# Edge tiles of 127 rows in place of 128 in a graph-layer kernel

## The diff under test

A tile holds 127 edges, a group 14 x 127 = 1778, and 200,000 edges take 113 groups where they took 112 (of 1792). Every edge-stage instruction that had 128 edges on partitions, or 256 on the free axis, has 127 or 254. The feature load of a group is two DMAs, of partitions 0 to 111 and of 112 to 126, where it was one; the features' semaphore counts 32 where it counted 16. `LAG` goes from 15 to 17, and the unrolled and looped parts of the edge stage are laid out anew. The cut diff (array shapes and slices that only follow are left out where marked):

```diff
--- before.py
+++ after.py
@@ -47,7 +47,8 @@
 
 
     TG = 14
-    GE = TG * L
+    ET = L - 1
+    GE = TG * ET
     NG = -(-E // GE)
     TAIL0 = E - GE
     OVER = NG * GE - E
@@ -61,8 +62,9 @@
     GOVER = NE * L - E
     OUTSIDE = -1000.0
     UNROLL = 2 * PAIRS
-
-    LAG = 15
+    MOST = 112
+
+    LAG = 17
     AHEAD = 2
     NSTEP = NTR + LAG + 2
     NZ = max(NT + 1, NG + 4)
@@ -166,10 +168,10 @@
         hTw = sb("hTw", [L, 2, L])
         Qhi = sb("Qhi", [L, 2, HID], f32r)
         Qlo = sb("Qlo", [L, 2, HID], f32r)
-        ehi = sb("ehi", [L, 2, 2 * L], f32r)
-        elo = sb("elo", [L, 2, 2 * L], f32r)
-        dist = sb("dist", [L, 2, 2 * L])
-        ohT = sb("ohT", [L, 2, 2, L], f32r)
+        ehi = sb("ehi", [L, 2, 2 * ET], f32r)
+        elo = sb("elo", [L, 2, 2 * ET], f32r)
+        dist = sb("dist", [L, 2, 2 * ET])
+        ohT = sb("ohT", [L, 2, 2, ET], f32r)
         oh = sb("oh", [L, 2, 2, L], f32r)
         hhi = sb("hhi", [L, 2, 2, AW], f32r)
         hlo = sb("hlo", [L, 2, 2, AW], f32r)
@@ -292,8 +294,8 @@
             return (a, a + max(0, b - a) // unroll * unroll)
 
 
-        GROUP_LOOPS = [rounded(4, LAG + 2, 4), rounded(LAG + 5, NG - 1, 4)]
-        EDGE_LOOPS = [rounded(4 * PAIRS, (LAG + 2) * PAIRS, UNROLL), rounded((LAG + 5) * PAIRS, (NG - 1) * PAIRS, UNROLL)]
+        GROUP_LOOPS = [rounded(4, LAG + 2, 4), rounded(LAG + 5, NG - 3, 4)]
+        EDGE_LOOPS = [rounded(4 * PAIRS, (LAG + 2) * PAIRS, UNROLL), rounded((LAG + 5) * PAIRS, (LAG + 5 + (NG - 3 - LAG - 5) // 4 * 4) * PAIRS, UNROLL)]
 
         def apart(eng):
 
@@ -361,19 +363,19 @@
                         sp.wait_ge(s.row_ok, 1)
                         sp.dma_start(local_row_dram, local_row[0:NG, :]).then_inc(s.local_st, 16)
 
-                def edge_slice(g, size):
+                def edge_slice(g, size, at=0):
 
                     if g.turn is None:
-                        e0 = TAIL0 if g.k == NG - 1 else g.k * GE
+                        e0 = (TAIL0 if g.k == NG - 1 else g.k * GE) + at
                         return slice(e0, e0 + size)
                     assert g.last < NG - 1
-                    return bass.ds(g.i * GE, size)
+                    return bass.ds(g.i * GE + at, size)
 
                 def load_idx(g):
                     if g.least(4):
                         sp.wait_ge(s.pre_ok, PAIRS * (g.i - 3))
                         apart(sp)
-                    sp.dma_start(idx[:, g.k % 4, :], src[edge_slice(g, GE)].rearrange("(p t) -> p t", t=TG)).then_inc(idx_sem[g.k % 4], 16)
+                    sp.dma_start(idx[0:ET, g.k % 4, :], src[edge_slice(g, GE)].rearrange("(p t) -> p t", t=TG)).then_inc(idx_sem[g.k % 4], 16)
 
                 load_idx(Step(0))
                 load_idx(Step(1))
@@ -397,11 +399,12 @@
                     if g.least(2):
                         sp.wait_ge(s.eT_ps, PAIRS * (g.i - 1))
                         apart(sp)
-                    sp.dma_start(e_in[:, b, :, :], edge_attr[edge_slice(g, GE), :].rearrange("(p t) d -> p t d", t=TG)).then_inc(e_sem[b], 16)
+                    sp.dma_start(e_in[0:MOST, b, :, :], edge_attr[edge_slice(g, MOST * TG), :].rearrange("(p t) d -> p t d", t=TG)).then_inc(e_sem[b], 16)
+                    sp.dma_start(e_in[MOST:ET, b, :, :], edge_attr[edge_slice(g, (ET - MOST) * TG, MOST * TG), :].rearrange("(p t) d -> p t d", t=TG)).then_inc(e_sem[b], 16)
                     if g.least(2):
                         sp.wait_ge(s.oh_ok, PAIRS * (g.i - 1))
                         apart(sp)
-                    sp.dma_start(col[:, b, :], local_dram[bass.ds(g.i, 1), :].rearrange("o (p t) -> (o p) t", t=TG)).then_inc(col_sem[b], 16)
+                    sp.dma_start(col[0:ET, b, :], local_dram[bass.ds(g.i, 1), :].rearrange("o (p t) -> (o p) t", t=TG)).then_inc(col_sem[b], 16)
 
                 def zero_tile(t):
                     sp.dma_start(sums_dram[t.span(L), :], zeros[:, :]).then_inc(zero_sem[t.k % 4], 16)
@@ -567,8 +570,8 @@
                                 apart(pool)
                             for t in (2 * u, 2 * u + 1):
                                 nc.gpsimd.indirect_dma_start(
-                                    out=P_in[:, b, t, :], out_offset=None, in_=P_dram[:, :],
-                                    in_offset=bass.IndirectOffsetOnAxis(ap=idx[:, g.k % 4, t:t + 1], axis=0)
+                                    out=P_in[0:ET, b, t, :], out_offset=None, in_=P_dram[:, :],
+                                    in_offset=bass.IndirectOffsetOnAxis(ap=idx[0:ET, g.k % 4, t:t + 1], axis=0)
                                 ).then_inc(gathered[b][u], 16)
 
                     run(pool, NG, gather, 4, [rounded(4, NG, 4)])
@@ -664,7 +667,7 @@
                         act.wait_ge(row_sem[g.k % 2], 16 * g.uses(2))
                     if u.least(2):
                         act.wait_ge(s.ohT_ok, u.i - 1)
-                    nc.scalar.activation(dist[:, u.k % 2, :], row[:, g.k % 2, 2 * L * at:2 * L * (at + 1)],
+                    nc.scalar.activation(dist[:, u.k % 2, :], row[:, g.k % 2, 2 * ET * at:2 * ET * (at + 1)],
                                          ACT.Abs, bias=minus_part[:, 0:1]).then_inc(s.dist_ok, 1)
 
                 def node_slot(at, t):
@@ -694,13 +697,13 @@
                         act.wait_ge(s.eT_ps, u.i + 1)
                         if u.least(2):
                             act.wait_ge(s.pre_ps, u.i - 1)
-                        nc.scalar.copy(ehi[:, u.k % 2, :], eT_bank[u.k % 2][:, 0:2 * L]).then_inc(s.ehi_ok, 1)
+                        nc.scalar.copy(ehi[:, u.k % 2, :], eT_bank[u.k % 2][:, 0:2 * ET]).then_inc(s.ehi_ok, 1)
                     v = u.back(2)
                     if v.within(NU):
                         act.wait_ge(s.pre_ok, v.i + 1)
                         if v.least(2):
                             act.wait_ge(s.sums_ps, v.i - 1)
-                        nc.scalar.activation(hhi[:, v.k % 2, :, 0:HID], pre[:, v.k % 2, :, :], ACT.Relu).then_inc(s.hi_ok, 1)
+                        nc.scalar.activation(hhi[0:ET, v.k % 2, :, 0:HID], pre[0:ET, v.k % 2, :, :], ACT.Relu).then_inc(s.hi_ok, 1)
                     if u.within(NU):
 
                         act.wait_ge(s.dist_ok, u.i + 1)
@@ -775,7 +778,7 @@
 
                 def turn_rows():
                     dve.wait_ge(s.tail_masked, 1)
-                    nc.vector.tensor_copy(local_row[0:NG, :].rearrange("g (t p) -> g p t", p=L),
+                    nc.vector.tensor_copy(local_row[0:NG, :].rearrange("g (t p) -> g p t", p=ET),
                                           local[0:NG, :].rearrange("g (p t) -> g p t", t=TG)).then_inc(s.row_ok, 1)
                     dve.wait_ge(s.flag_ps, 1)
                     nc.vector.tensor_copy(flag[:, :], node_bank[1][:, 0:1]).then_inc(s.flag_ok, 1)
@@ -894,8 +897,8 @@
                         dve.wait_ge(gathered[g.k % 2][at], 32 * g.uses(2))
                         if v.least(2):
                             dve.wait_ge(s.lo_ok, v.i - 1)
-                        nc.vector.tensor_tensor(pre[:, b, :, :], pre_bank[b][:, :].rearrange("p (t c) -> p t c", t=2),
-                                                P_in[:, g.k % 2, 2 * at:2 * at + 2, :], ALU.add).then_inc(s.pre_ok, 1)
+                        nc.vector.tensor_tensor(pre[0:ET, b, :, :], pre_bank[b][0:ET, :].rearrange("p (t c) -> p t c", t=2),
+                                                P_in[0:ET, g.k % 2, 2 * at:2 * at + 2, :], ALU.add).then_inc(s.pre_ok, 1)
                     g, at = u.group(PAIRS), u.k % PAIRS
                     if at == 1 and g.back(LAG + 3).within(NTR):
                         finish_tile(g.back(LAG + 3))
@@ -908,14 +911,14 @@
                         dve.wait_ge(s.hi_ok, w.i + 1)
                         if w.least(2):
                             dve.wait_ge(s.sums_ps, w.i - 1)
-                        nc.vector.scalar_tensor_tensor(hlo[:, b, :, 0:HID], pre[:, b, :, :], 0.0,
-                                                       hhi[:, b, :, 0:HID].bitcast(f32), ALU.max, ALU.subtract).then_inc(s.lo_ok, 1)
+                        nc.vector.scalar_tensor_tensor(hlo[0:ET, b, :, 0:HID], pre[0:ET, b, :, :], 0.0,
+                                                       hhi[0:ET, b, :, 0:HID].bitcast(f32), ALU.max, ALU.subtract).then_inc(s.lo_ok, 1)
                     if u.within(NU):
 
                         dve.wait_ge(s.ehi_ok, u.i + 1)
                         if u.least(2):
                             dve.wait_ge(s.pre_ps, u.i - 1)
-                        nc.vector.tensor_tensor(elo[:, u.k % 2, :], eT_bank[u.k % 2][:, 0:2 * L], ehi[:, u.k % 2, :].bitcast(f32),
+                        nc.vector.tensor_tensor(elo[:, u.k % 2, :], eT_bank[u.k % 2][:, 0:2 * ET], ehi[:, u.k % 2, :].bitcast(f32),
                                                 ALU.subtract).then_inc(s.elo_ok, 1)
                     if v.within(NU):
                         g, at = v.group(PAIRS), v.k % PAIRS
@@ -923,8 +926,8 @@
```

(16 more changed lines are left out.)

## The computation

```python
h = relu(layernorm(x))                              # (12500, 128)
rel_inputs  = concat([h[senders], h[receivers], relations], -1)   # (200000, 384)
rel_effects = relu(rel_inputs @ re_w1 + re_b1) @ re_w2 + re_b2    # hidden 256, out 128
agg_effects = segment_sum(rel_effects, receivers, 12500)
updated     = relu(concat([h, agg_effects], -1) @ ea_w1 + ea_b1) @ ea_w2 + ea_b2
out         = x + updated
# called with relations=edge_attr_128, senders=src, receivers=dst (dst is sorted)
```

## Baseline

| | value |
|---|---|
| time, median of two runs | 2198.32 us |
| the profiled execution's span | 2198.8 us |
| TensorE matmul busy | 1901.7 us (86%) |
| TensorE weight load busy | 1834.9 us (83%) |
| VectorE (DVE) busy | 1737.5 us (79%) |
| GpSimd (POOL) busy | 1613.0 us (73%) |
| ScalarE (ACT) busy | 1534.3 us (70%) |
| chain that ended last, by engine | PE 35%, SyncE queue 24%, DMA 14%, issue 12%, POOL 8%, DVE 6% |
| DMA | 462.80 MB, 257429 packets, mean 210 GB/s |
| HBM | 397.39 MB read, 50.83 MB written |

### One profiled run, no edit

One profiled execution on the slowest core, in us unless ns is written; L12 is line 12 of the kernel. 1 busy time (PEld: TensorE's weight loads), 2 busy tenths in 40 slices (PEclk: granted clock), 3 DMA queues, 4 the chain that ended last, 5 costly groups with the idle time before them and its releaser, 6 DMA issues.

```text
span 2198.8 us, 59224 instructions
## 1 busy us (share of the span) xinstructions
PE 1901.7 (86%) x14932; PEld 1834.9 (83%) x14932; DVE 1737.5 (79%) x3872; ACT 1534.3 (70%) x3792; POOL 1613.0 (73%) x1608
## 2 busy tenths in 40 slices
PE   4768788898998989889889898998889888989997
PEld 3667788798988888889889888988888888888986
DVE  6967777787878888878878788887888778878884
ACT  4656666676777777767767677776777777767774
POOL 3367777777777777777777777777777777777773
PEclk9989999999999999999999999999999999999998
DMA  8777676677776777677777677776677777777773
GB/s 244 261 231 222 203 203 204 205 207 215 206 215 201 206 226 216 195 212 223 208 195 219 206 215 212 213 218 207 208 212 212 211 210 214 213 210 218 209 216 97
DMA packets 257429, 462.80 MB, mean 210 GB/s; under 512 B 72656, under 2 KB 172536, under 8 KB 257384
## 3 DMA queue, kind: packets, MB, share of 16 engines
q1 hardware_dynamic: 181688, 256.34, 37.2%
q0 software_dynamic: 75264, 205.62, 33.9%
q10 hardware_dynamic: 432, 0.33, 0.1%
HBM read 397.39 MB, written 50.83 MB: 204 GB/s over the span
## 4 chain that ended last, share of the span: by engine, by line
PE 35%; SPq 24%; DMA 14%; issue 12%; POOL 8%; DVE 6%; DVEq 0%; ACT 0%; POOLq 0%; ACTq 0%
SPq L384 15%; POOL area L569 8%; DMA sums_dram<-win_out 5%; PE bank L1130 4%; PE bank L1099 4%; PE bank L1102 4%; PE bank L1100 4%; PE bank L1131 4%; PE bank L1103 4%; PE bank L1101 4%; PE bank L1081 4%; DMA S_in<-sums_dram 3%; DMA e_in<-in_edge_attr 3%; DVE hlo L911 1%; DMA area<-P_dram,idx 1%
## 5 line engine op out<-in xcount | busy, mean ns | idle before, releaser
L569 POOL DMA_INDIRECT area<-P_dram,idx x1568 | 1574.1, 1004 | 486.4 <-issue 452.4
L897 DVE TENSOR_TENSOR area<-bank,area 128x512 f32<-128x512 f32 x784 | 540.7, 690 | 330.6 <-issue 187.1
L703 ACT ACTIVATE hhi<-area 128x512 fp32r<-128x512 f32 x784 | 498.3, 636 | 402.0 <-DVE area L897 311.1
L1130 PE MATMUL bank<-hhi,oh 128*128 128x258 f32 x1568 | 482.9, 329 | 119.7 <-DVE hlo L911 119.3
L911 DVE SCALAR_TENSOR_TENSOR hlo<-area,hhi 128x512 fp32r<-128x512 f32 x784 | 537.2, 685 | 0.0
L1099 PE MATMUL bank<-whi,ehi 128*128 128x256 f32 x1568 | 516.3, 329 | 0.0
L1102 PE MATMUL bank<-Qhi,ohT 128*128 128x256 f32 x1568 | 448.4, 286 | 0.0
L1100 PE MATMUL bank<-wlo,ehi 128*128 128x256 f32 x1568 | 448.0, 286 | 0.0
L1101 PE MATMUL bank<-whi,elo 128*128 128x256 f32 x1568 | 445.2, 284 | 0.0
L1103 PE MATMUL bank<-Qlo,ohT 128*128 128x256 f32 x1568 | 442.5, 282 | 0.0
L1130 PEld LDWEIGHTS bank<-hhi,oh 128*128 128x128 f32 x1568 | 304.7, 194 | 139.0 <-DVE hlo L911 123.0
(11 more groups left out here) (73 smaller groups left out, 2164.9 us busy)
## 6 DMA issues: line engine op xcount, KB each, us to landing
e_in<-in_edge_attr SPq DMA_DIRECT2D x112, 896.0 KB
row<-local_row_dram SPq DMA_DIRECT2D x112, 448.0 KB, 4.8
area<-P_dram,idx POOLq DMA_INDIRECT x1568
sums_dram<-zeros SPq DMA_DIRECT2D x116, 129.0 KB
win<-sums_dram SPq DMA_DIRECT2D x112, 129.0 KB
sums_dram<-win_out SPq DMA_DIRECT2D x112, 129.0 KB
P_dram<-area SPq DMA_DIRECT2D x25, 512.0 KB, 3.4
S_in<-sums_dram SPq DMA_DIRECT2D x98, 129.0 KB
```

The lines of the kernel that those rows point to most:

```text
L569: nc.gpsimd.indirect_dma_start(out=P_in[:, b, t, :], out_offset=None, in_=P_dram[:, :], in_offset=bass.IndirectOffsetOnAxis(ap=idx[:, g.k ...
L703: nc.scalar.activation(hhi[:, v.k % 2, :, 0:HID], pre[:, v.k % 2, :, :], ACT.Relu).then_inc(s.hi_ok, 1)
L897: nc.vector.tensor_tensor(pre[:, b, :, :], pre_bank[b][:, :].rearrange("p (t c) -> p t c", t=2), P_in[:, g.k % 2, 2 * at:2 * at + 2, :], A ...
L1130: nc.tensor.matmul(o, oh[:, b, t, :], hhi[:, b, t, :], start=(at == 0 and t == 0), stop=False)
```

## Forecast, written ahead of the run

The prediction took GpSimd's gathers to bound the edge stage and summed 2198 us before, 18 us for 14 more gathers and 3 us for a closing step to 2219 us, with a range of 2070 to 2330 us.

## Timing with the edit

The edit cost 117.4% of the run time.

The changed kernel takes 4784.57 us (median of two runs, 4778.29 to 4790.86) against 2198.32 us: 2.174 times the time of before, 95% interval 2.166 to 2.181. The profiled execution's span is 4776.3 us. The prediction was 2219 us with a range of 2070 to 2330 us.

What follows compares the result with a forecast made beforehand.

Steps and rivals of the forecast that it cites:

- What bounds the kernel: Edge stage: GpSimd's gathers bound it, 1.31 us each with issue, 18.4 us per group of fourteen.
- The gather's own price: Edge stage, GpSimd: a gather of 127 rows was taken to cost what one of 128 does, 1.31 us with issue.
- The second feature load and the SyncE queue: Edge stage, SyncE queue: about one issue more per group, 0.5 us, absorbed by 0.9 us a group of waiting.
- One group more and a longer tail: Edge stage and its end: 14 gathers more add 18 us, the larger LAG's closing step 3 us.
- closing step: End of the edge stage: the larger LAG adds one step without edges, a node tile alone, roughly 3 us.
- The range and the chances: Whole kernel: 2070 to 2330 us; 0.35 faster by over 2%, 0.37 within 2%, 0.28 slower by over 2%.
- dearer case: Edge stage: a gather dearer by 0.1 us adds 158 us, giving 2377 us; no chance of its own.
- faster case: Edge stage: gather below 1.2 us, SyncE queue or VectorE sets 17.3 us a group; 124 us off, about 2095 us.

## Looking back

### Why the prediction was wrong

The prediction put 21 us where 2586 us went: it held that a gather of 127 rows costs GpSimd what one of 128 does. It costs 1.6 us more, 1582 times, and that is the main cause.

- **What bounds the kernel: right.** The prediction said that GpSimd's gathers, 1.31 us each, fill the edge stage. They did, and they fill it after the change (2.90 us each, back to back, 4580 us of a span of 4776.3 us). This is why their price counts in full.
- **The gather's own price: the step that failed, and the main cause.** The prediction took 1.31 us for both row counts in its sum, with a dearer gather only as a case 0.1 us apart. In the trace it is 2.55 us of work in place of 0.95, and with the 0.3 us of issue 1582 x (2.90 - 1.31) = 2515 us. With the kernel before changed in nothing but its gathers, to 127 rows, the time was 4649.45 us; with the changed kernel's gathers and their index load put back to 128 rows, the gather took 946 ns and the time was 2554.57 us. The packets show what is different: 528 a gather in place of 48. Read by their sizes they are one list of 127 rows and fifteen of 127 entries of 4 bytes, where 128 rows make sixteen lists of eight; that GpSimd's time goes into these entries is inferred. A kernel with fourteen row counts put the price on rows in a list, the count divided by its largest divisor up to 16: 0.95 us at 8 (128 rows), 1.01 at 11 (121 rows), 1.30 at 31 (124), 1.67 at 61 (122), 2.56 at 127, about 13.5 ns for each row more. The prediction had cases with a cheaper and with a dearer gather, but no row that priced one of 127 rows, and should have kept a much wider range for it.
- **The second feature load and the SyncE queue: judged too lightly, hidden by the gathers.** The prediction gave the queue 0.5 us more a group against 0.9 us of slack. It missed the other loads of 127 partitions. In the changed kernel with gathers of 128 rows the index load behind the column load took 5.3 us to issue in place of 0.5, and the queue set the pace. With the column load put back as well the time was 2398.74 us, with the feature load unsplit as well 2261.1 us. So, once the gathers are cheap, the column load was worth 156 us and the split 138 us. In the changed kernel as it is neither shows in the time, as the queue waits 762.0 us for the node output there.
- **One group more and a longer tail: the right kind, small.** The prediction had 18 us for the 14 gathers more and 3 us for a closing step. With gathers, column and feature loads at 128 the gathers spanned 2063 us, 11 more than before, and the time behind the last one was 47 us, 16 more. It missed 35 us ahead of the first gather: in every kernel with 113 groups the SyncE queue is held up behind two stores over 113 partitions, one for each group, and in none with 112. No run changed these stores alone.
- **The range and the chances.** 2070 to 2330 us rested on a gather's price, with its issue, between 1.2 and 1.4 us, and left out even the prediction's own dearer case, 2377 us. Its faster case had a group at 17.3 us, for which it gives no row: by its own slack of 0.9 us less 0.5 the SyncE queue would have set 18.0 us, 45 us off the sum and not 124. Slower by over 2%, which is what came, had a chance of 0.28.

### What to carry to other kernels

Take the row or partition count of every DMA in a change, look for its largest divisor up to 16, and divide: here a gather's price went by that quotient, not by the rows (0.95 us at 8, 1.67 us at 61, 2.56 us at 127); of a load the runs show only 128 partitions against 127. A count that merely follows from the change, like 112 groups turned to 113, belongs in the list. Once one cost is found by putting a part back, look at the chain again: here each part put back showed the next wait behind it.

### What the runs showed of the hardware

- The packets of a gather, read as lists by their sizes, are k lists of rows and 16 - k lists of 4-byte entries as long as those, k the largest divisor of the row count up to 16: 48 packets for 128 rows, 528 for 127, and the 194944 packets of the kernel with fourteen row counts come out exactly by this count, in all and size by size. GpSimd's time for a gather went by the rows in a list: 0.952 us at 8, 1.673 at 61, 2.556 at 127 (medians of that kernel).
- The column load (7 KB) over 127 partitions is itself issued by the SyncE queue in 0.23 us, less than the 0.33 us over 128; the DMA behind it pays, 5.3 us (median) for the index load in the changed kernel with gathers of 128 rows. In the changed kernel as it is this shows twice a group, a median of 5.61 us on the index load behind the column load and 4.22 us on the zero store behind the index load, each after one of 127 partitions.
- The stall came too with one feature load, 4.61 us (median), in the kernel before with its column load alone changed. What holds the queue in it no run tells.
